# A transformer block on eight cores: the turn's one order of work replaced by four, other PSUM banks for the last steps' transposes, and a feed-forward part in units of two token blocks

### What is the reference?

```python
h = _L0_tok_ref(x, W, b, cls)                    # 4 images, 3137 tokens of 128 features
h = h + _L0_attn_ref(_layernorm(h), ...)         # gated delta rule
h = h + _L0_ffn_ref(_layernorm(h), ...)

# attention, token by token, with a 128 x 128 state carried along
q, k, v = l2norm(silu(conv(xWq))), l2norm(silu(conv(xWk))), silu(conv(xWv))
alpha, beta = sigmoid(xWa), sigmoid(xWb)
Sk = einsum('bij,bj->bi', St, kt)
Sn = a * (St - b * Sk[:, :, None] * kt[:, None, :]) + b * vt[:, :, None] * kt[:, None, :]
ot = einsum('bij,bj->bi', Sn, qt)
return (rmsnorm(o) * silu(xWg)) @ Wo.T + bo

# feed-forward: the gate g is a mean over all tokens, so it needs the last token's attention
gh  = relu(einsum('bsd,hd->bsh', x, gfc1_w) + gfc1_b)
g   = (einsum('bsh,eh->bse', gh, gfc2_w) + gfc2_b).mean(axis=1)         # 8 task vectors
W1m = W1 + einsum('be,efd->bfd', g, tv_W1);  b1m = b1 + g @ tv_b1       # F = 512
W2m = W2 + einsum('be,edf->bdf', g, tv_W2);  b2m = b2 + g @ tv_b2
h   = relu(x @ W1m.T + b1m)
res = x + h @ W2m.T + b2m
return layernorm(res) * lng + lnb
```

### Which lines change?

- A turn's pieces become named functions (`..._turn`), and each engine calls them in four orders: `opening` for turns 0 to 2, `steady` for 3 to 12, `closing` for 13 to 15, `last` for 16 to 18. The order of `steady` is the order of the old `body` on every engine.
- From step 9 on (`DRAIN`), the transposes and products that used bank 7 use banks 1 and 3, and those of the last step banks 0 and 4, each with waits of its own.
- The identity products stand at other places (18 in place of 17), and the merging of the last norm's weights and the first product of W1's half stand in the `last` turns, in bank 2.
- The mixed bias b1 is computed on GpSimd from a transposed copy of the task vectors' biases, not on TensorE; the product for b2 stands ahead of the mixing.
- The feed-forward part has units of 2, 2, 2, 2, 2, 1, 1 and 1 blocks, the last with its 65 rows alone, four buffers for the hidden values and for y. The additions of b2 and of the last norm's shift are done in place, ahead of the units; VectorE adds the epsilon that GpSimd added.

```diff
-UNIT = 4
-UNITS = -(-SLOTS // UNIT)
+UNIT = 2
+UNIT_STARTS = (0, 2, 4, 6, 8, 10, 11, 12, SLOTS)
+EARLY_SLOTS = 4
+KEPT_SLOTS = 10
-BUSY = (3, 2, 3, 2)
+DRAIN = STEPS - 4
+AHEAD = (4, 2)
...
         def ogT_bank(s):
-            return bank[7] if s < STEPS - 1 else bank[1]
+            if s == STEPS - 1:
+                return bank[0]
+            return bank[7] if s < DRAIN else bank[1]
         def hnT_bank(s):
-            return bank[7] if s < STEPS - 1 else bank[3]
+            if s == STEPS - 1:
+                return bank[4]
+            return bank[7] if s < DRAIN else bank[3]
...
-        def turns(body):
+        def turns(opening, steady, closing, last):
             for t in range(STEPS + STAGES - 1):
-                body(*(t - stage for stage in range(STAGES)))
+                order = opening if t < 3 else steady if t < STEPS else closing if t < STEPS + 3 else last
+                order(*(t - stage for stage in range(STAGES)))
...
 # ScalarE
+            def closing(*stages):
+                cdecay_turn(*stages)
+                ssq_turn(*stages)
+                state_queries_second_turn(*stages)
+                corrections_second_turn(*stages)
...
+            def last(*stages):
+                output_squares_first_turn(*stages)
+                keep_ogt_of_last_turn(*stages)
+                hnt_turn(*stages)
+                relu_turn(*stages)
...
                     if k == 0:
-                        need(act, out_ps, u - 1)
-                    nc.scalar.activation(hid[u % 2][k][:, 0:w], ...
+                        need(act, out_ps, u - 3)
+                    nc.scalar.activation(hid[u % 4][k][:, 0:w], ...
...
 # GpSimd
+            pool.wait_ge(g_ready, 1)
+            nc.gpsimd.tensor_tensor(b1_terms[:, :, :], tvb1[:, :, :], g_all[:, :].unsqueeze(2).broadcast_to([D, NE, FB]), ALU.mult).then_inc(b1_step, 1)
+            for i, half in enumerate((4, 2, 1)):
+                pool.wait_ge(b1_step, i + 1)
+                nc.gpsimd.tensor_tensor(b1_terms[:, 0:half, :], b1_terms[:, 0:half, :], b1_terms[:, half:2 * half, :], ALU.add).then_inc(b1_step, 1)
+            pool.wait_ge(b1_step, 4)
+            nc.gpsimd.tensor_tensor(b1mix[:, :], b1_terms[:, 0, :], b1nat[:, :], ALU.add).then_inc(b1_ready, 1)
...
 # VectorE, feed-forward part
-            biased(0)
-            shift_h1(0)
-            biased(1)
+            biased(0, EARLY_SLOTS)
+            biased(EARLY_SLOTS, SLOTS - EARLY_SLOTS)
+            dve.wait_ge(hn_ready, STEPS)
+            shift_h1(KEPT_SLOTS, SLOTS - KEPT_SLOTS)
...
             for u in range(UNITS):
...
+                if u > 0:
+                    centre(u - 1)
...
+                if u > 0:
+                    finish(u - 1)
...
+                nc.vector.tensor_scalar(fve[u % 2][0:p, 0:n], fmv[u % 2][0:p, 0:n, 1], 1.0, EPS, ALU.mult, ALU.add).then_inc(fve_ready, 1)
...
-                if u + 2 < UNITS:
-                    biased(u + 2)
-                if u + 1 < UNITS:
-                    shift_h1(u + 1)
...
 # TensorE
             def transposed_output(h):
                 pe.wait_ge(og_ready, h + 1)
...
-                if h < STEPS - 1:
+                if h < DRAIN:
                     need(pe, relu_ready, h)
-                else:
+                elif h == DRAIN:
                     pe.wait_ge(ssq_ready, STEPS)
                     pe.wait_ge(P_ready, STEPS)
+                elif h < STEPS - 1:
+                    pe.wait_ge(h1_ready, h)
+                else:
+                    pe.wait_ge(X6_ready, STEPS)
...
+            def last(*stages):
+                transposed_output_turn(*stages)
+                state_change_first_turn(*stages)
+                output_change_first_turn(*stages)
+                level_update_4_turn(*stages)
+                keys_by_state_second_turn(*stages)
+                output_product_turn(*stages)
+                level_blocks_5_turn(*stages)
+                queries_by_state_second_turn(*stages)
+                solve_second_turn(*stages)
+                level_update_5_turn(*stages)
+                keep_busy(stages, STEPS - 3, 1)
+                state_change_second_turn(*stages)
+                output_change_second_turn(*stages)
+                start_half_turn(*stages)
+                keep_busy(stages, STEPS - 2, 4)
+                transposed_output_of_last_turn(*stages)
+                level_blocks_6_turn(*stages)
+                keep_busy(stages, STEPS - 2, 2)
+                output_product_of_last_turn(*stages)
+                merge_norms_turn(*stages)
+                keys_by_state_first_turn(*stages)
+                level_update_6_turn(*stages)
+                keep_busy(stages, STEPS - 2, 1)
+                hnt_turn(*stages)
+                queries_by_state_first_turn(*stages)
+                solve_first_turn(*stages)
+                keep_busy(stages, STEPS - 1, 2)
+                keep_busy(stages, STEPS - 2, 2)
+                gf_turn(*stages)
...
-            keep_busy(BUSY[3])
+            pe.wait_ge(g_ready, 1)
+            mm(bank[7][:, 0:D], g_T[:, 0:1].broadcast_to([NE + 1, D]), tvb2[:, :], start=True, stop=True).then_inc(b2_ps, 1)
+            idle_products(bank[6], AHEAD[1])
             for e in range(NE):
                 pe.wait_ge(ident_g_ready, e + 1)
                 ins = mm(half1, ident_g[:, e, :], flat(tv1[:, e, HALF_FB:FB, :]), start=False, stop=(e == NE - 1))
             ins.then_inc(w1_ps, 1)
-            pe.wait_ge(g_ready, 1)
-            for k in range(FB):
-                ins = mm(bank[3][:, k:k + 1], tvb1[:, k * D:(k + 1) * D], g_T[0:NE, :], start=True, stop=True)
-            ins.then_inc(b1_ps, 1)
-            mm(bank[7][:, 0:D], g_T[:, 0:1].broadcast_to([NE + 1, D]), tvb2[:, :], start=True, stop=True).then_inc(b2_ps, 1)
...
-            hidden(0)
-            for u in range(1, UNITS - 1):
-                hidden(u)
-                output(u - 1)
-            output(UNITS - 2)
-            hidden(UNITS - 1)
-            output(UNITS - 1)
+            for u in (0, 1, 2, 3):
+                hidden(u)
+            output(0)
+            output(1)
+            hidden(4)
+            output(2)
+            output(3)
+            output(4)
+            hidden(5)
+            hidden(6)
+            output(5)
+            hidden(7)
+            output(6)
+            output(7)
```

More of the change, by code:

```diff
@@ L574, in body, with keep_ogt_turn, opening @@
                     nc.scalar.copy(kT[e % 4][:, 0:n, :], split(kT_bank(e), n, C)).then_inc(kT_ready, 1)
+            def keep_ogt_turn(e, f, i, jj, c, h, m):
                 if on(c) and c < STEPS - 1:
                     keep_ogT(c)
-            turns(body)
-            act.wait_ge(ln_ps, 1)
-            nc.scalar.copy(lng_lnb[:, :, :], split(bank[5], 2, D)).then_inc(ln_ready, 1)
+            def opening(*stages):
+                xs_shifted_turn(*stages)
+                cdecay_turn(*stages)
+                logit_turn(*stages)
+                kd_turn(*stages)
+                gates_turn(*stages)
+                ssq_turn(*stages)
+                slot_known_turn(*stages)
+                v_turn(*stages)
+                k_turn(*stages)
+                ssk_turn(*stages)
+                qt_turn(*stages)
+                kt_turn(*stages)
@@ L583, in _ @@
+            def last(*stages):
+                output_squares_first_turn(*stages)
+                keep_ogt_of_last_turn(*stages)
+                hnt_turn(*stages)
+                relu_turn(*stages)
+            turns(opening, steady, closing, last)
             act.wait_ge(g_ready, 1)
@@ L714, in body, with opening, steady @@
                     pool.wait_ge(Xd_kept, jj + 1)
-            turns(body)
+            def opening(*stages):
+                hist_turn(*stages)
+                knorm_turn(*stages)
+                clear_x_turn(*stages)
+                expo_turn(*stages)
+                var1e_turn(*stages)
+                rstd1_turn(*stages)
+                level_masks_turn(*stages)
+            def steady(*stages):
+                clear_x_turn(*stages)
+                vneg_turn(*stages)
+                hist_turn(*stages)
+                vshift_turn(*stages)
+                knorm_turn(*stages)
+                x_reset_turn(*stages)
+                expo_turn(*stages)
+                var2e_turn(*stages)
+                rstd2_turn(*stages)
+                output_scale_turn(*stages)
+                var1e_turn(*stages)
+                rstd1_turn(*stages)
+                yd_kept_turn(*stages)
+                xd_kept_turn(*stages)
@@ new lines, in closing @@
+            def closing(*stages):
+                knorm_turn(*stages)
+                x_reset_turn(*stages)
+                vneg_turn(*stages)
+                expo_turn(*stages)
+                vshift_turn(*stages)
+                var2e_turn(*stages)
+                rstd2_turn(*stages)
+                output_scale_turn(*stages)
+                yd_kept_turn(*stages)
+                xd_kept_turn(*stages)
```

(112 more changed lines are left out.)

468 lines of the change are left out of this document (374 added, 94 removed).

### What does the profiler show before the change?

How to read it: one execution, slowest core, us unless ns; L and a number is a source line. 1 busy time by engine, 2 the same in 40 slices (tenths; PEclk the granted TensorE clock), 3 DMA queues, 4 the chain that set the end, 5 groups by cost and what they waited for, 6 DMA issues and landing times.

```text
span 226.9 us, 9434 instructions; the slowest of 8 cores (223.0 to 226.9 us)
## 1 busy us (share of the span) xinstructions
PE 208.5 (92%) x3313; PEld 176.9 (78%) x3313; DVE 179.3 (79%) x835; ACT 134.0 (59%) x563; POOL 91.9 (41%) x250
## 2 busy tenths in 40 slices
PE   6499998999999999999999999999999799999950
PEld 6256786989999989898999989888776588656950
DVE  7076878787989898989989898999887545786794
ACT  2025664858686878677786878787566416373120
POOL 2713454453545546373635454645254140002032
PEclk9659999999999999999999999999999969999996
DMA  5665993000000000000000000000000000000111
GB/s 69 111 138 162 290 264 89 4 3 3 4 4 3 0 7 1 3 6 3 3 6 3 3 4 3 4 6 3 3 1 4 0 0 3 0 1 0 49 46 58
DMA packets 9806, 7.75 MB, mean 34 GB/s; under 512 B 1277, under 2 KB 8369, under 8 KB 9760
## 3 DMA queue, kind: packets, MB, share of 16 engines
q1 hardware_dynamic: 9506, 6.78, 12.0%
q10 hardware_dynamic: 254, 0.37, 0.6%
HBM read 6.30 MB, written 0.85 MB: 32 GB/s over the span
## 4 chain that ended last, share of the span: by engine, by line
PE 75%; issue 8%; POOL 7%; DVE 4%; DMA 3%; ACT 1%; POOLq 0%; ACTq 0%; DVEq 0%
PE bank L1265 5%; PE bank L1266 5%; PE bank L1487 5%; PE bank L1218 4%; PE bank L1195 4%; PE bank L1499 3%; DMA few_rows<-in_biases_dram 3%; PE bank L1381 3%; PE bank L1356 2%; PE bank L1313 2%; PE bank L1357 2%; PE bank L1314 2%; PE bank L1455 2%; PE bank L1430 2%; PE bank L1305 2%
## 5 line engine op out<-in xcount | busy, mean ns | idle before, releaser
L634 POOL TENSOR_TENSOR oscale<-ovar,half_neg 128x2 f32<-128x2 f32 (+1 forms) x13 | 8.9, 685 | 35.0 <-DVE ovar L841 35.0
L1218 PE MATMUL bank<-Xd,newblk 32*32 32x32 f32 x800 | 16.5, 195 | 0.8 <-DVE newblk L824 0.8
L1195 PE MATMUL bank<-Yd,Bm 32*32 32x32 f32 x800 | 16.5, 194 | 0.0
L1265 PE MATMUL bank<-SA,xs 128*128 128x256 f32 x50 | 15.8, 400 | 0.0
L472 ACT COPY xs<-xs 51x259 f32<-51x259 f32 (+1 forms) x13 | 5.2, 398 | 17.7 <-DVE xs L947 17.6
L1266 PE MATMUL bank<-SB,xs 128*128 128x256 f32 x50 | 15.4, 391 | 0.0
L1218 PEld LDWEIGHTS bank<-Xd,newblk 32*32 32x32 f32 x800 | 11.1, 106 | 5.4 <-DVE newblk L824 1.6
L1195 PEld LDWEIGHTS bank<-Yd,Bm 32*32 32x32 f32 x800 | 11.3, 105 | 4.4 <-DVE Yd L835 0.6
L672 POOL TENSOR_TENSOR expo<-euler,logit 128x4 f32<-128x4 f32 x13 | 13.2, 1017 | 3.4 <-ACT logit L491 3.4
L722 POOL TENSOR_SCALAR fve<-fmv 128x4 f32<-128x4 f32 (+1 forms) x4 | 1.4, 350 | 32.1 <-DVE fmv L1130 32.1
L835 DVE STREAM_TRANSPOSE Yd<-Xd 128x64 f32<-128x64 f32 (+1 forms) x52 | 12.6, 243 | 1.8
(11 more groups left out here) (224 smaller groups left out, 733.5 us busy)
## 6 DMA issues: line engine op xcount, KB each, us to landing
tv<-in_L_ffn_tv_W_dram SPq DMA_DIRECT2D x16, 256.0 KB
out_dram<-y SPq DMA_DIRECT2D x3, 256.0 KB, 2.4
xt<-in_x_dram SPq DMA_DIRECT2D x1, 331.5 KB
rhs_all<-in_projections_dram ACTq DMA_DIRECT2D x1, 257.0 KB
w1nat<-in_L_ffn_W_dram SPq DMA_DIRECT2D x1, 256.0 KB
w2nat<-in_L_ffn_W_dram SPq DMA_DIRECT2D x1, 256.0 KB
xt<-in_x_dram SPq DMA_DIRECT2D x1, 204.0 KB
cwA<-in_taps_dram SPq DMA_DIRECT2D x2, 96.0 KB
```

The source lines that it names most:

```text
L1195: ins = mm(blk[sub(r), b], Bm[s % 3][sub(r), b, sub(r)], Yd[s % 3][sub(r), b, :], start=True, stop=True)
L1218: ins = mm(xps[sub(r), b], newblk[k][sub(r), b, :], Xd[s % 3][sub(r), b, :], start=True, stop=True)
L1265: mm(t, xs[f % 2][:, now:now + C], SA[:, 0:256], start=True, stop=False)
```

### How long did it take before?

| | |
|---|---|
| median of 3 runs | 228.57 us (227.07 to 254.06) |
| profiled execution, its own time | 228.58 us |
| its span (core 5, the slowest) | 226.9 us |
| spans of all cores | 223.0 to 226.9 us |
| mean granted TensorE clock, die 0 / die 1 | 0.969 / 0.968 |
| busy over the span | PE 92%, PEld 78%, DVE 79%, ACT 59%, POOL 41% |
| first and last update of the state's first chunk of a step | 46.7 and 178.1 us |
| gate ready, feed-forward part begins | about 190 us |

### Faster or slower?

The edit saved 3.3% of the run time.

The kernel after the change takes 221.53 us (median of 4 runs, 220.86 to 221.72), beside 228.57 us (227.07 to 230.0) for the kernel before in the same comparison; the ratio is 0.967 with an interval of 0.963 to 0.971 (0.969 between these medians). One more execution of the kernel before took 254.06 us; such slow executions are left out of the times and ratios of this document. The profiled execution has a span of 219.7 us on its slowest core, core 5 as before, and 218.0 us in the median of its cores, beside 226.9 and 224.0.

What follows compares the result with a forecast made beforehand. TensorE was taken to bound the steady turns and VectorE the feed-forward end; drain 2.0, opening and closing 1.0 and feed-forward 3.3 us (1.0 + 1.8 + 0.5) sum to 6.3 us, from 228.57 to 222.3 us, range 218.5 to 226.3.

Steps and rivals of the forecast that it cites:

- The steady turns cost what they did: Steady turns, bound by TensorE: order unchanged, so ten of nineteen turns should cost what they did.
- Drain, 2.0 us, by other banks and identity products placed elsewhere: Drain up to the gate: relu wait gone with other banks, identity products cheaper under real waits; 2.0 us off.
- the bank's wait of 0.55 us: Drain, at 178.16: chain runs through ScalarE's relu because the next step's transpose wanted bank 7; other banks remove this.
- Identity products lie on the chain and should cost less elsewhere: Drain: identity products on the chain, 1.23 us in one place, should cost less under real waits; within the 2.0 us.
- the way to a slower kernel: Clock staying at its lower level into mixing and first hidden products, stretching some 8 us to twice that; near 230 us.
- Opening and closing, 1.0 us: Opening and three closing turns: 1.0 us off together, a guess from the little idle time TensorE has there.
- The products for b1 leave TensorE, 1.0 us: Feed-forward part: eight b1 matmuls, 0.98 us, leave TensorE's path; idle GpSimd finishes the sum long before the first relu.
- The first output of two blocks comes 1.8 us earlier: Feed-forward part: first output of two blocks takes half of four's 3.57 us, so VectorE starts 1.8 us earlier.
- VectorE sets the end, and 0.5 us is left over there: Feed-forward end: moved additions save 2.5 us; epsilon additions, short instructions and a GpSimd wait return 2.0; 0.5 us net.

### Why was the prediction right, and which of its steps were not?

**The main cause.** The change moves two parts of the kernel that stand one behind the other. In the profiled executions, by the medians of the cores, the feed-forward part from the gate to the end went from 37.0 us (33.9 + 3.1) to 33.7 us (31.4 + 2.3), and the same 3.3 us came when that part alone was put into the kernel before. The end of the attention part, from the first update of the state to the gate, went from 141.8 to 139.2 us on cores at full clock. Of these 2.6 us the new banks alone gave 0.9, and the rest came only with the banks, the closing turns' order and the last turns' order together. Another 0.9 to 1.3 us went on the six of eight cores whose clock fell in the drain before (their last update to gate took 11.5 to 11.9 us, that of the other two 10.6) and took 8.4 to 8.5 us on every core after.

On the slowest core, core 5, the sum is 7.2 us: 3.4 us in the feed-forward part, 2.5 us from the first update to the gate, and 1.3 us by an earlier first update (46.7 to 45.4 us). That last part is luck and no doing of the orders, since in the median that mark moved the other way by 0.5 us. The clock gave this core nothing: before, it fell in the drain (11.7 us in place of 10.6), and after, it fell in the last updates (132.2 us where the other cores took 130.7 to 130.9).

**The steady turns cost what they did** was right: on core 4 each of the state's updates in the first 107 us behind the first one falls within 0.2 us of its place in the other trace.

**Drain, 2.0 us, by other banks and identity products placed elsewhere.** The size was near (2.2 us from the last update to the gate at full clock, and 0.4 us of updates), the reason a third of it: the banks alone, put into the kernel before, gave 0.9 us. With all else of the change kept, sharing bank 7 again cost 2.2 us, the old order in the last turns 1.4 us, the old order in the closing turns 1.8 us: each of the three loses more than half of the gain. Early variance makes the gated output early, the free bank lets its transpose go at once, the last turns ask for it ahead of other work, and ScalarE copies it ahead of the relu. With bank 7 shared, or without the early variance, the transpose waits at its early place in TensorE's order, and the state's products wait behind it. With the old last turns the updates stay as they are, but the output product starts 0.7 us later, and the last step's variance stands behind the statistics. The prediction saw the bank's wait of 0.55 us in the chain and took its removal for the gain.

**Identity products lie on the chain and should cost less elsewhere** was half of the matter. In the chain of waits of core 4, at full clock in both kernels, they stand with 3.36 us before and with 2.40 us after, though their number went from 17 to 18; how much of that shortens the drain no run shows. Without any of them the kernel was not faster: it took 225.48 us, ratio 0.993 to the kernel before, with 1.1 us more from the last update to the gate and 1.4 us more behind it. The clock fell on all eight cores, and with them it fell on one. Before the change core 3 shows such a fall: busy for 3.75 of 5.00 us, and then a granted clock of 0.66 over the next five, its lower level for part of them (columns: stretch, its length, busy PE, PEld, DVE, ACT, POOL, clock, DMA share, GB/s).

```profile
175.00:180.00 5.00, 3.75 (x22) 2.58 (x21) 2.60 (x11) 1.63 (x8) 0.79 (x3) 1.00 0.00 0
180.00:185.00 5.00, 4.84 (x26) 4.75 (x27) 1.83 (x7) 0.92 (x4) 1.60 (x4) 0.66 0.00 0
```

After the change TensorE is busy for 4.65 of the same 5 us on core 3, and seven of eight cores keep the full clock through the drain. The slowest, core 5, does not:

```profile
165.00:170.00 5.00, 4.81 (x53) 3.69 (x53) 3.83 (x18) 3.69 (x15) 1.64 (x3) 1.00 0.02 3
170.00:175.00 5.00, 5.00 (x42) 4.36 (x41) 3.80 (x17) 2.34 (x11) 3.19 (x11) 0.89 0.00 2
175.00:180.00 5.00, 4.75 (x27) 4.09 (x26) 2.40 (x11) 2.49 (x11) 0.77 (x2) 0.77 0.00 0
```

Its clock fell behind a stretch in which TensorE was hardly idle, and why stays open. The Trainium skill, "TensorE: Matmul & The Clock Gate", part 1, says that the default state is throttled and activity releases the throttle; the kernel without identity products agrees, core 5 after the change does not show it. The prediction named the clock, but only as the way to a slower kernel: it turned out to be 0.9 to 1.3 us of the gain on six cores.

**Opening and closing, 1.0 us** missed: the opening gave nothing that shows, and the closing order gave 0.1 us as long as the last turns had the old order (140.9 us from the first update to the gate with the new banks alone, 140.8 with the closing order too). What it is worth, 1.8 us, shows only together with the last turns' order and the banks.

**The products for b1 leave TensorE, 1.0 us** was near: from the gate to the first hidden product core 5 took 5.80 us before and 4.92 us after, 0.9 us less. The product for b2 and two identity products were moved in the same stretch, and no run separates them.

**The first output of two blocks comes 1.8 us earlier** was right: 10.63 us from the first hidden product to the first unit's output before, 8.84 us after.

**VectorE sets the end, and 0.5 us is left over there** missed by its size: the term of the sum that was too small is what the new arrangement gives back. Core 5 from the first output to the last y, before:

```profile
206.27:223.80 17.53, 12.52 (x89) 10.38 (x87) 15.51 (x61) 3.89 (x8) 4.98 (x8) 0.97 0.10 31
```

and after:

```profile
199.73:217.40 17.67, 14.36 (x120) 13.83 (x119) 14.81 (x68) 4.94 (x16) 5.18 (x8) 1.00 0.15 45
```

The additions that left this stretch took 2.6 us, as forecast (2.5). But 2.8 us came back, where the forecast had 2.0: 1.9 us of busy time by shorter instructions and the epsilon, 0.5 us of waiting for GpSimd, and some 0.3 us of short gaps. So VectorE has 0.70 us less to do, and the stretch is 0.14 us longer. It waits for TensorE as long as before, 1.6 us behind the first output, and sets the end only from the third output on. Units of four with everything else of the new part took 3.1 us more, but VectorE finishes a unit there only behind the next unit's output, and up to 2.1 us of the 3.1 can be that order. What small units and the additions moved ahead give by themselves stays open.

**Not in the sum at all:** the end behind the last y fell from 3.1 to 2.3 us. The last store now carries 65 rows, 32.5 KB in place of 64. It is also not issued right behind a large one any more: before, one of 256 KB was issued 0.4 us ahead of it, after, one of 64 KB 1.4 us ahead. From issue to landing a store of 64 KB took 2.2 us on core 0 before and 1.5 us after. No run separates size and distance; the kernel with units of four, whose last store has 65 rows and follows one of 256 KB by 1.5 us, shows 2.3 us too.

In sum, 6.3 us were forecast and 7.0 us measured between the medians of one comparison (228.57 to 221.53), 6.0 us between the median cores of the profiled executions. At full clock the end of the attention part gave 2.6 us of the forecast 3.0, the way to the first output 2.7 of 2.8, and VectorE's stretch none of 0.5. The last store (0.8 us) made up for most of this. The rest was the clock on most cores and the earlier first update on the slowest one, and neither was in the sum; so far the match is luck.

### What carries over to other kernels?

At the end of a staged pipeline, where engines run out of other work, look for the chain of one step through all engines, and change its bank, the producer's place and the consumer's place together: here a bank alone gave 0.9 us of 2.6, and any two of the three changes together gave no more than 1.0 us. An early place in a queue pays only when its input is there; if it isn't, it blocks what stands behind it. Before taking idle products off the chain of waits, ask what they wait with and what the clock was behind them: here taking them out cost 2.5 us. And where an engine finishes one unit only behind the arrival of the next, look at that order and at the size of the unit together: with units of four, some 2 us of ready work stood behind a wait of 4.69 us.

### What did the runs show of the hardware that was not expected?

The same kernel, with nearly the same work in the same place, kept its clock on one core and lost it on the next: before the change core 4 was busy for 3.70 of the 5 us from 175 us on and held full clock to the gate, and core 3, busy for 3.75, fell right behind them. It cost core 3 1.3 us (11.9 us from the last update to the gate, beside 10.6). It seems to vary from execution to execution as well: over whole executions of the kernel before, the mean granted clock of core 0 was 0.968 in one and 0.991 in another.

In one execution, that of the new banks alone, two cores of a die had a granted clock of 0.81 from about 198 us to the end of TensorE's work, and their gate to last y took 36.0 us where the other six took 33.9. Core 2:

```profile
199.00:215.00 16.00, 16.00 (x99) 13.58 (x98) 9.61 (x36) 2.75 (x4) 2.72 (x4) 0.81 0.06 17
```

The Trainium skill, "TensorE: Matmul & The Clock Gate", part 1, tells of a peak-current limit that takes a whole die to 13/16 of the clock; the value agrees, but here two cores of the die showed it and two did not.
